# Layer 0 of a two-layer convolutional attention: another order of loads, stores and mask work, one batch in each turn of the loop

## The edit

The loads of a pair's operands, until now issued in its first step, are put into a function `begin_pair`. For the first pair of a batch it is called in the last step of the turn before, ahead of the store of the second half of `y`; in the loop's eighth step the spreading of the gate goes behind it. The residual is loaded in four quarters instead of two halves, each with a semaphore of its own. The mask's arithmetic on VectorE goes from step 10 to step 15, its store from step 11 to step 16, and one addition of GpSimd behind an exponential sum.

```diff
@@ -164,7 +164,7 @@
         z_ps, zc_ok, stage_ok, ze_ok, zn_ok, mul_ok, at_ok = (
             sem(n) for n in ("z_ps", "zc_ok", "stage_ok", "ze_ok", "zn0_ok", "mul_ok", "at_ok"))
         zi_in, z2_ok = sem("zi_in"), sem("z2_ok")
-        res_in = [sem("res_in0"), sem("res_in1")]
+        res_in = [sem(f"res_in{n}") for n in range(4)]
         pre_ok, wo_ps, y_ok, tot_ok = (sem(n) for n in ("pre_ok", "wo_ps", "y_ok", "tot_ok"))
         lm_ps, cen_ok, sq_ok, ssq_ok, lv_ps, rc_ok, re_ok, rv_ok, ru_ok, rn_ok, nrm_ok, fin_ok = (
             sem(n) for n in ("lm_ps", "cen_ok", "sq_ok", "ssq_ok", "lv_ps", "rc_ok", "re_ok", "rv_ok", "ru_ok", "rn_ok",
@@ -296,10 +296,11 @@
                     for c in range(CC):
                         sp.dma_start(xq[:, c, :], x[one(b), :, c, :].rearrange("o p n -> (o p) n")).then_inc(x_in, 16)
 
-                def load_residual(b, g):
+                def load_residual(b, n):
+                    g, own = n // 2, slice(n % 2 * 2, n % 2 * 2 + 2)
                     sp.wait_ge(wsp_in, 16)
-                    sp.dma_start(home(b)[:, g], x[one(b), :, :, g * HALF:(g + 1) * HALF]
-                                 .rearrange("o p c n -> (o p) c n")).then_inc(res_in[g], 16)
+                    sp.dma_start(home(b)[:, g, own], x[one(b), :, own, g * HALF:(g + 1) * HALF]
+                                 .rearrange("o p c n -> (o p) c n")).then_inc(res_in[n], 16)
 
                 def store_y(b, g):
                     sp.wait_ge(wsp_in, 16)
@@ -384,17 +385,22 @@
                         load_first_operands(mb + 1 + (u + 1) // PAIRS, nxt, mb * 448 + 1344 if nxt == 0 else None)
                         load_second_queries(nxt)
 
+                def begin_pair(kind, mb, s):
+                    if not (kind == "first" and s == 0):
+                        wait(sp, t_ps, mb * 2 * S + 2 * S + 2 * s)
+                        load_second_keys(s // NT, 1)
+                    first_operands(kind, mb, s)
+
                 def step(kind, mb, s):
                     u, t = s // NT, s % NT
                     it = mb * PAIRS + PAIRS + u
                     nxt = (u + 1) % PAIRS
                     prev = evicted(kind, s)
                     late = kind == "first" and s <= NT
-                    if t == 0 and not (kind == "first" and s == 0):
-                        wait(sp, t_ps, mb * 2 * S + 2 * S + 2 * s)
-                        load_second_keys(u, 1)
-                    if t == 0 and not late:
-                        first_operands(kind, mb, s)
+                    if t == 0 and s and not late:
+                        begin_pair(kind, mb, s)
+                    if kind == "full" and s == 8:
+                        spread_gate(mb + 2)
                     if prev and prev[0] == "qk":
                         q = prev[1]
                         store_qk(mb, q)
@@ -411,24 +417,29 @@
                     if t == NT - 1 and ahead(kind, u):
                         load_maxima(it + 1, nxt)
                     if kind == "last" and s == 9:
-                        for g in range(NH):
-                            sp.wait_ge(res_in[g], B * 16 - 16)
-                            sp.wait_ge(qk_ps, B * 16)
-                            load_residual(B - 1, g)
+                        sp.wait_ge(qk_ps, B * 16)
+                        for n in range(4):
+                            sp.wait_ge(res_in[n], B * 16 - 16)
+                            load_residual(B - 1, n)
+                    if kind == "last" and s == 4:
+                        sp.wait_ge(v_ps, mb * NT + 2 * NT)
+                        for n in range(4):
+                            load_residual(mb, n)
+                    if kind == "full":
+                        if s == 7:
+                            sp.wait_ge(se1_ps, mb + 3)
+                            load_residual(mb, 0)
+                        if s == 8:
+                            load_residual(mb, 1)
+                        if s == 9:
+                            for n in (2, 3):
+                                load_residual(mb, n)
                     if kind != "first":
-                        for g, at in enumerate((4, 5) if kind == "last" else (7, 9)):
-                            if s == at:
-                                if kind == "last":
-                                    sp.wait_ge(v_ps, mb * NT + 2 * NT)
-                                else:
-                                    sp.wait_ge(se1_ps, mb + 3)
-                                load_residual(mb, g)
-                        for g, at in enumerate((26, 31)):
-                            if s == at:
-                                sp.wait_ge(fin_ok, mb * UNITS + g * CC + CC)
-                                store_y(mb, g)
+                        if s == 26:
+                            sp.wait_ge(fin_ok, mb * UNITS + CC)
+                            store_y(mb, 0)
                     if kind != "last":
-                        if s == 7:
+                        if s == 7 and kind == "first":
                             spread_gate(mb + 2)
                         if s == 4:
                             sp.wait_ge(v_ps, mb * NT + 2 * NT)
@@ -440,7 +451,7 @@
                         if s == (12 if kind == "first" else 8):
                             sp.wait_ge(qk_ps, mb * 16 + 32)
                             load_x(mb + 2)
-                        if s == 11:
+                        if s == 16:
                             store_mask(mb + 2)
                         if s == 27:
                             if kind == "first":
@@ -455,6 +466,12 @@
                                      wsplit[:].rearrange("p h n -> p (h n)").bitcast(F32)).then_inc(ws_out, 16)
                         if ahead(kind, u):
                             sp.dma_start(wr[:], w_raw[one(it + 1)].rearrange("o p n -> (o p) n")).then_inc(wr_in, 16)
+
+                    if s == S - 1 and kind != "last":
+                        begin_pair("full", mb + 1, 0)
+                    if s == S - 1 and kind != "first":
+                        sp.wait_ge(fin_ok, mb * UNITS + UNITS)
+                        store_y(mb, 1)
 
                 for i in range(2):
                     sp.sem_inc(qd_out[i], 1)
@@ -888,7 +905,7 @@
 
                 def residual(mb, k):
                     g, o = k // CC, k % CC
-                    act.wait_ge(res_in[g], mb * 16 + 16)
+                    act.wait_ge(res_in[k // 2], mb * 16 + 16)
                     act.wait_ge(cs_ok, mb * 2 + 3)
                     act.activation(home(mb)[:, g, o, :], home(mb)[:, g, o, :], ACT.Identity, bias=vec_at("bo", o),
                                    scale=cw_old[:, o:o + 1]).then_inc(pre_ok, 1)
@@ -1202,7 +1219,7 @@
                             pool(b, 1)
                         if s == 9:
                             cell_rows(b)
-                        if s == 10:
+                        if s == 15:
                             cell_mask(b)
 
                 dve.memset(mean_w[:], 1.0 / C)
@@ -1348,7 +1365,7 @@
                     if t in (2, 4) and not (kind == "first" and s < NT):
                         refine(it - 1, t // 4)
                     if kind != "first":
-                        if s - 9 in range(UNITS) and (s - 9) % CC:
+                        if s - 9 in range(UNITS) and (s - 9) % CC and s != 11:
                             total(mb, s - 9)
                         for g, o, at in ((0, 1, 15), (0, 2, 16), (0, 3, 17), (1, 1, 21), (1, 2, 22), (1, 3, 23)):
                             if s == at:
@@ -1362,6 +1379,8 @@
                                 if s == NORMAL_AT[g][o]:
                                     normal(mb, g, o)
                     collect(kind, mb, s, 0)
+                    if kind != "first" and s == 11:
+                        total(mb, 2)
                     if t == NT - 1 and not (kind == "first" and s < NT):
                         divide(it - 1)
                     if s % NT == 3:
```

## The program it belongs to

```python
sp = einsum('bchw,nc->bnhw', x, Wsp) + bsp
mg = (adaptive_avg_pool2d(sigmoid(sp), 7, 7) > 0.5)          # mask, 8 heads x 7 x 7
mask = mg[..., ih[:, None], iw[None, :]]                     # spread to 32 x 32
cw = sigmoid(relu(x.mean((2, 3)) @ Wse1.T + bse1) @ Wse2.T + bse2)
xf = (x * cw[:, :, None, None]).reshape(B, C, N).transpose(0, 2, 1)
Q, K, V = heads(xf @ Wq.T + bq), heads(xf @ Wk.T + bk), heads(xf @ Wv.T + bv)
scores = einsum('bhnd,bhmd->bhnm', Q, K) / d ** 0.5
bias = (1 - mf[:, :, :, None] * mf[:, :, None, :]) * -1e9
attn = softmax(scores + bias) @ V                            # back to (B, N, C)
y = layernorm(xf + attn @ Wo.T + bo) * gamma + beta
```

## Where the time went without the edit

| | before |
|---|---|
| median of 3 runs | 3946.81 us (3942.06 to 3952.17) |
| profiled execution, its own time | 3946.14 us |
| its span in the trace | 3944.0 us |
| TensorE matmuls (PE) busy | 3674.5 us, 93% |
| VectorE (DVE) busy | 2094.4 us, 53% |
| ScalarE (ACT) busy | 1949.0 us, 49% |
| GpSimd (POOL) busy | 1925.9 us, 49% |
| mean granted TensorE clock | 0.973 of full speed |

### One profiled run, no edit

The page is one execution under the profiler, slowest core; times in us unless marked ns, Lnnn a source line. Parts: engine busy times, 40 slices in busy tenths (PEclk is TensorE's granted clock), DMA queues, the critical chain, the costliest instruction groups (busy, mean ns, idle before and its releaser), DMA issues. The chain is left out here.

```text
span 3944.0 us, 49352 instructions
## 1 busy us (share of the span) xinstructions
PE 3674.5 (93%) x14816; PEld 2140.7 (54%) x14816; DVE 2094.4 (53%) x2730; ACT 1949.0 (49%) x2831; POOL 1925.9 (49%) x1047
## 2 busy tenths in 40 slices
PE   4889999999999999999999757899999999999997
PEld 3546555556565465565565324455555555555554
DVE  4454452543534543534534213677777686868676
ACT  1234444454453444453453532665657575757564
POOL 0366687687686785786876960022213130303030
PEclk8999999999999999999999977999999999999998
DMA  6254535444464554355353214336454554646352
GB/s 209 85 151 140 168 104 153 148 128 144 130 177 120 138 161 139 120 160 157 104 152 118 56 41 125 96 99 179 116 169 127 152 151 133 187 109 202 96 157 78
DMA packets 249877, 530.40 MB, mean 134 GB/s; under 512 B 45008, under 2 KB 50768, under 8 KB 247536
## 3 DMA queue, kind: packets, MB, share of 16 engines
q1 hardware_dynamic: 249584, 526.81, 45.3%
HBM read 326.65 MB, written 115.34 MB: 112 GB/s over the span
## 5 line engine op out<-in xcount | busy, mean ns | idle before, releaser
L1292 POOL TENSOR_TENSOR zacc<-zacc,prob 128x1024 f32<-128x1024 f32 x448 | 1072.2, 2397 | 295.0 <-ACT prob L856 294.2
L856 ACT ACTIVATE prob<-ps_t 128x1024 f32<-128x1024 f32 x512 | 524.9, 1025 | 1043.0 <-PE ps_o L691 515.9
L1151 DVE TENSOR_REDUCE nmax<-ps_s 128x1 f32<-128x1024 f32 x512 | 626.0, 1223 | 776.9 <-PE ps_s L675 776.2
L1864 ACT ACTIVATE prob<-ps_s,nmax 128x1024 f32<-128x1024 f32 x512 | 569.6, 1113 | 504.8 <-DVE nmax L1993 502.1
L1993 DVE TENSOR_REDUCE nmax<-ps_s 128x1 f32<-128x1024 f32 x512 | 602.0, 1217 | 228.8 <-PE ps_s L1695 214.3
L1707 PE MATMUL ps_o<-prob,vs 128*64 128x512 f32 x2048 | 500.0, 609 | 5.0 <-DVE vs L2004 4.4
L691 PE MATMUL ps_o<-prob,vt 128*64 128x512 f32 x2048 | 500.5, 610 | 1.1 <-ACT prob L856 1.1
L656 PE MATMUL ps_t<-qa,ka 128*128 128x512 f32 x1024 | 458.2, 448 | 37.5 <-ACT prob L856 28.5
L675 PE MATMUL ps_s<-ka,qa 128*128 128x512 f32 x1024 | 359.0, 432 | 65.6 <-DMA ka<-mask_rows 43.3
L657 PE MATMUL ps_t<-qb,kb 70*128 70x512 f32 x1024 | 408.4, 399 | 0.0
L2174 POOL TENSOR_TENSOR al<-stage,ah 128x1024 fp32r<-128x1024 f32 x32 | 76.1, 2377 | 603.5 <-ACT ah L1912 603.5
(11 more groups left out here) (227 smaller groups left out, 5311.1 us busy)
## 6 DMA issues: line engine op xcount, KB each, us to landing
wm<-split_weights SPq DMA_DIRECT2D x114, 512.0 KB, 4.4
split_queries_keys<-sh SPq DMA_DIRECT2D x128, 256.0 KB, 2.0
split_queries_keys<-sl SPq DMA_DIRECT2D x128, 256.0 KB, 2.2
wqk<-split_qk_weights SPq DMA_DIRECT2D x60, 512.0 KB, 4.3
xraw<-in_x SPq DMA_DIRECT2D x8, 2048.0 KB, 7.9
qa<-split_queries_keys SPq DMA_DIRECT2D x32, 512.0 KB
ka<-split_queries_keys SPq DMA_DIRECT2D x32, 512.0 KB
qb<-split_queries_keys SPq DMA_DIRECT2D x32, 512.0 KB
```

The lines of the kernel that those rows point to most:

```text
L856: act.activation(prob[SLOT[i]][:], ps_t[:], ACT.Exp).then_inc(exp_ok, 1)
L1151: dve.tensor_reduce(nmax[:, at:at + 1], ps_s[:], AX_X, ALU.max, negate=True).then_inc(max_ok, 1)
L1292: pool.tensor_tensor(zacc[j][:], zacc[j][:], prob[SLOT[2 * s + j]][:], ALU.add).then_inc(zacc_ok, 1)
L1864: act.activation(prob[SLOT[i + j]][:], ps_s[j][:], ACT.Exp, bias=nmax[:, n:n + 1], accum_out=zsum[:, n:n + 1]).then_inc(exp_ok, 1)
```

## On the chip

Faster: a run takes 1.6% less time than it did.

The changed kernel takes 3885.86 us (median of 4 runs, 3880.17 to 3891.35), the kernel before in the same comparison 3949.49 us: a ratio of 0.9839, 95% interval 0.9815 to 0.9863, so 54 to 73 us faster. The profiled execution took 3891.35 us, the slowest of the four.

What follows compares the result with a forecast made beforehand. The prediction took TensorE to bound layer 0, with only its short waits to win. Terms of 26, 10, 5 and 1 us made 42; less 7 for new waits, 35 us gave 3912 us, range 3888 to 3938.

Steps and rivals of the forecast that it cites:

- ScalarE's exponentials: TensorE's waits for ScalarE's exponentials in layer 0: the prediction does not name them and gives them no size.
- new waits of other engines: Layer 0: 7 us deducted from the 42 us sum for waits other engines will show once the targeted ones are gone.
- the row maxima: Row search's waits for VectorE's row maxima, layer 0: moving mask arithmetic from step 10 to 15 returns 5 of 18.2 us.
- the slowed matmuls: Matmuls behind the wait at the loop's turn boundary, 0.63 us instead of 0.39: 1.5 us each turn, 10 us in all.
- the operand waits: Row search's waits for `ka` at seven boundaries and seven pair starts: earlier loads remove 26 of 33.8 us.
- the total's place: GpSimd's total put behind its exponential sum: worth little, 1 us.
- The strongest way to a loss that the forecast saw: Mask stores delay query and key stores; TensorE waits some 8 us in seven turns, near 3968 us; held unlikely.

## Afterwards

### Why the prediction fell short

The direction and most of the mechanism were right, the size was not: 3912 us was predicted, a gain of 35 us with a lower end of 3888, and the gain was 63.6 us (3885.86 us), just outside the range. Two steps of the forecast failed. It put nothing into its sum for ScalarE's exponentials, which gave 7.5 us, and it took 7 us off for new waits of other engines, which came to 0.8 us. Two terms were too small besides, the row maxima and the slowed matmuls, and one was too large, the operand waits.

The main cause of the gain is that the operand loads go out earlier in the one queue. With the first pair's loads put back behind the store of `y` and the jump into the next turn, a turn of the loop took 270.2 us instead of 265.6; with a whole half of the residual and the gate copies put back in front of the second pair's loads, it took 269.7 us. That is 4.6 and 4.1 us a turn. The mask's place, together with that of GpSimd's addition (the total), was a side cause, 2.9 us a turn. The three single losses sum to 11.6 us, the whole change gained 8.9 us a turn: in the second pair, where the loads and the mask both act, they sum to 6.8 us and the kernel before had lost only 4.8, so there they overlap.

- The waits of the row search for the operands (`ka`): forecast 26 us gone, measured 22.0 us (33.8 to 11.8). Right in kind and nearly in size. The forecast counted seven turn boundaries and seven pair starts; in the trace the loop's waits over 1 us stood at its five jumps and in the second pair of its six turns. The two longest that are left, 3.9 and 3.3 us, lie in the first and the last turn, outside the loop.
- The slowed matmuls behind a wait: forecast 10 us, priced only at the turn's boundary. TensorE's busy time in layer 0 fell by 15.0 us, since the wait in step 9 had such a stretch as well, in four of the six turns: granted clock 0.80 in the 8.6 us behind one of them in the kernel before. With half a residual and the gate copies back, the second pair of one turn lost 2.4 us by the wait and 2.9 us by slower matmuls.
- VectorE's row maxima: forecast 5 us, and 1 us for the total's place, measured 10.2 us (18.2 to 8.0). The wait of 1.7 us in step 11 of each turn is gone. The mask had to leave that step for it: with the mask back in step 10, and the total left behind the exponential sum, the time was 3931.3 us, and with both put back 3910.55 us.
- ScalarE's exponentials were not in the sum at all, and that step failed outright: TensorE's waits for them at the turn, 0.8 to 1.6 us at each of five jumps, went away, and its waits for them as a whole fell by 7.5 us. The store of `y`, 1 MB, had been issued just ahead of ScalarE's own jump, and ScalarE stood still there for 3.5 us a turn, where a 16 KB packet of instructions started 1.7 to 2.5 us late; now it is 1.8 us, and the packet starts within 0.4 us. The forecast looked at the jump of the issuing engine alone. With the loads before the jump but behind the store the waits for `ka` stayed as low as in the changed kernel (11.3 us), yet ScalarE's gap was 4.8 us and a turn lost 3.9 us. So the earlier issue saves the operand waits, and the place ahead of the store saves ScalarE's.
- The 7 us taken off for waits that other engines would show once these were gone: 0.8 us came. TensorE is busy for 264.6 of a turn's 265.2 us.
- Added up from 35 us: 6.2 us of this deduction, 4.2 of the row maxima, 7.5 of the exponentials and 5.0 of the slowed matmuls were missed, and 4.0 of the operand waits were too much. That makes 18.9 us, the distance to the 53.9 us of the trace.
- The strongest way to a loss that the forecast saw, the mask's 28 stores holding the queue for 13 us in front of the stores of queries and keys: they do hold it (13.8 us, and the next store of `sh` goes out at 1076.60), yet the third pair takes 66.3 us as before. As the forecast argued, the two buffers `sh`, through which queries and keys leave, carry it.

The account is of the profiled executions, whose layer 0 ends 53.9 us sooner. The medians differ by 63.6 us; the 10 us between the two are not traced to anything, the traced execution of the changed kernel is the slowest of its four, and the interval of the gain begins at 54 us.

### What to carry to other kernels

Where one engine issues all transfers, put the loads that a later step waits for ahead of every large store or load that nobody waits for, and ahead of a loop's jump; look at all engines that jump there, not only at the one that issues, and at the trace's instruction packets when one of them stands still for no reason that its rows give. Price a wait of TensorE with the slowed matmuls behind it: here waits of 2.1 to 2.4 us cost 2.4 us where the clock stayed up, and 4.2 to 5.2 us where it fell. Before small copies on VectorE are moved, look at what GpSimd runs beside them, since a reorder there, harmless by itself, can hold one of them for a whole sum of 2.4 us.

### What the runs showed of the hardware

ScalarE stood still for 1.8 us on the mean at a loop's jump when the 1 MB store of `y` was issued after it, and for 3.5 to 4.8 us when it was issued just ahead. The Trainium skill, in "Runtime: NRT & Kernel Launch", section "Instruction fetch mechanics", says that a taken branch whose target is not held by the engine forces a fetch of the target by DMA before execution can go on. The trace agrees: at each of the 40 jumps of the eight traces a 16 KB packet of the kind instruction ends 0.1 to 1.5 us before ScalarE goes on, and it starts 2.4 to 2.9 us behind ScalarE's last instruction where store and loads stand ahead of it, within 0.4 us in the changed kernel. Which engine a packet is for the trace does not say.

With the mask back in step 10, a VectorE copy of 8 partitions by a few dozen elements, 0.157 us by its median, took up to 2.36 us beside GpSimd's sums, and ended 0.03 us behind one. The Trainium skill, in "SBUF — State Buffer", section "SBUF: two separate sides", says that VectorE, in operations that use both of its ports, and GpSimd hold a shared pair of ports for a whole instruction, the other being blocked. The trace agrees: the copies took 0.67 us in place of 2.87 us once the total stood in front again and GpSimd had no sum in that stretch. In step 15 of the changed kernel the copies are held too (the longest 2.42 us), but no search follows there that would wait for them.

The matmuls behind a wait of 2.4 to 2.6 us, after a stretch without gaps, mostly took 0.63 us each instead of 0.39. In one turn of the kernel before they start 0.43 us apart where 0.23 is usual, near half the speed, at the lower of the clock's two levels, 1.2 and 2.4 GHz (granted clock 0.50 from 1231 to 1233 us):

```profile
1230.71 1.22 PE L675 MATMUL ps_s<-ka,qa 128*128 128x512 f32 x2 [2.49 <-DMA ka<-mask_rows]
1231.73 0.63 PE L565 MATMUL ps_f<-wvh,x0h 128*128 128x512 f32 x1
1232.16 0.63 PE L565 MATMUL ps_f<-wvl,x0h 128*128 128x512 f32 x1
```

Not every such wait is followed by it: with the loads behind the store, one wait of 2.48 us at the turn left the granted clock at 1.00 and four of 2.4 to 2.7 us did not, and with the mask and the total back the clock fell behind three of six waits of 1.7 us.
